# The second mixture of experts computed by blocks of scattered tokens instead of densely

**Profile.** The page is one execution under the profiler, slowest core; times in us unless marked ns, Lnnn a source line. Parts: engine busy times, 40 slices in busy tenths (PEclk is TensorE's granted clock), DMA queues, the critical chain, the costliest instruction groups (busy, mean ns, idle before and its releaser), DMA issues.

```text
span 885.0 us, 14115 instructions
## 1 busy us (share of the span) xinstructions
PE 766.8 (87%) x4534; PEld 544.9 (62%) x4534; DVE 656.2 (74%) x1188; ACT 362.2 (41%) x627; POOL 220.9 (25%) x220
## 2 busy tenths in 40 slices
PE   3997799998789999997668877787866999999997
PEld 1345466666668888886523433443445888888886
DVE  4996567675577777777779888888976666666665
ACT  2122233333422232222598787878863211211210
POOL 3750031240014344431500000000000344444440
PEclk9999699998589999999765555555556999999999
DMA  8200000000101111110069999888961011111111
GB/s 297 77 0 1 0 1 1 0 1 1 61 3 52 36 53 36 36 54 1 1 117 170 160 158 158 156 166 157 159 130 61 19 53 36 53 36 53 36 36 48
DMA packets 149043, 59.14 MB, mean 67 GB/s; under 512 B 137617, under 2 KB 143121, under 8 KB 149009
## 3 DMA queue, kind: packets, MB, share of 16 engines
q1 hardware_dynamic: 147904, 58.38, 30.5%
q10 hardware_dynamic: 1104, 0.34, 0.2%
HBM read 24.09 MB, written 1.05 MB: 28 GB/s over the span
## 4 chain that ended last, share of the span: by engine, by line
PE 61%; DVE 21%; issue 7%; ACT 4%; DMA 4%; DVEq 1%; POOL 0%; ACTq 0%; SPq 0%; POOLq 0%
PE psum L651 25%; PE psum L696 12%; DVE peaks L1511 11%; DMA area<-CT 3%; PE psum L788 2%; PE psum L687 2%; PE psum L487 2%; PE psum L813 2%; PE psum L523 2%; PE psum L574 2%; PE psum L488 2%; PE psum L490 2%; DMA keys<-in_conv 1%; PE psum L417 1%; PE psum L544 1%
## 5 line engine op out<-in xcount | busy, mean ns | idle before, releaser
L1635 POOL TENSOR_TENSOR wm_hi<-wm,unit 128x512 fp32r<-128x512 f32 x78 | 67.9, 871 | 482.0 <-PE psum L651 350.9
L1082 ACT ACTIVATE CT<-psum,nbias,qs 128x1024 int16<-128x1024 f32 x128 | 154.1, 1204 | 38.4 <-DVE nbias L1519 34.0
L788 PE MATMUL psum<-keys,area 96*128 96x512 bf16 x256 | 126.9, 599 | 42.8 <-ACT CT L1082 38.8
L1511 DVE TENSOR_REDUCE peaks<-psum 128x1 f32<-128x1024 f32 x128 | 155.6, 1216 | 8.9 <-PE psum L788 8.2
L651 PE MATMUL psum<-HT_hi,wm_hi 128*128 128x512 f32 x312 | 126.8, 406 | 0.2 <-ACT area L1038 0.2
L651 PE MATMUL psum<-HT_lo,wm_hi 128*128 128x512 f32 x312 | 124.9, 400 | 0.0
L651 PE MATMUL psum<-HT_hi,wm_lo 128*128 128x512 f32 x312 | 124.1, 398 | 0.0
L1038 ACT ACTIVATE area<-psum 128x512 f32<-128x512 f32 x78 | 46.4, 595 | 176.5 <-PE psum L651 176.5
L1416 DVE TENSOR_TENSOR area<-psum,area 128x512 f32<-128x512 f32 x78 | 53.9, 692 | 86.8 <-PE psum L651 64.9
L696 PE MATMUL psum<-wm_hi,hid_hi 128*128 128x256 f32 x312 | 101.6, 326 | 1.7 <-DVE hid_lo L1424 1.7
L802 PEld LDWEIGHTS psum<-VI,area 128*128 128x128 f16 x1024 | 56.7, 114 | 69.6 <-issue 61.7
(11 more groups left out here) (201 smaller groups left out, 1201.6 us busy)
## 6 DMA issues: line engine op xcount, KB each, us to landing
wm<-in_moe SPq DMA_DIRECT2D x39, 384.0 KB, 3.1
area<-CT SPq DMA_TRANSPOSE x128, 3.4
X<-in_x SPq DMA_DIRECT2D x1, 1024.0 KB, 8.2
CT<-in_ctxT SPq DMA_DIRECT2D x1, 1024.0 KB, 10.7
keys<-in_conv SPq DMA_DIRECT2D x1, 1024.0 KB, 13.9
out<-X SPq DMA_DIRECT2D x4, 256.0 KB, 2.2
rows<-in_rows SPq DMA_DIRECT2D x1, 792.0 KB, 12.8
wqkv<-in_wqkv SPq DMA_DIRECT2D x1, 768.0 KB, 8.7
```

Source lines behind the costliest of these rows:

```text
L788: last = mm(bank(logit_bank(n, h) + c), QS[:, u, :] if isinstance(u, int) else QS[:, bass.ds(u, 1), :].rearrange("p a c -> p (a c)"), KS[: ...
L1082: f(e16[:, h % 4, :], psum[:, at:at + 2, :].rearrange("p a n -> p (a n)"), ACT.Exp, bias=nbias[:, h % 4:h % 4 + 1], scale=qs[:, u:u + 1] i ...
L1511: red(peaks[:, h % 4:h % 4 + 1], psum[:, at:at + 2, :].rearrange("p a n -> p (a n)"), AX.X, ALU.max, negate=True).then_inc(peak_found, 1)
L1635: tt(wm_hi[:, slot, columns_], wm[:, slot, columns_], bass.AP(unit, 0, [[1, P], [0, n_]]), ALU.mult)\
```

**Timings so far.**

- the profiled execution's own time: 887.37 us
- span of the profile: 885.0 us
- TensorE busy: 766.8 us (87%)
- VectorE, ScalarE, GpSimd busy: 656.2, 362.2, 220.9 us
- gate and up matmuls of both mixtures (L651), three passes: 126.8 + 124.9 + 124.1 us
- down matmuls of both mixtures (L696), three passes: 101.6 + 88.0 + 88.0 us
- share of TensorE in the chain that ended last: 61%
- a tile's weights, 384 KB, from issue to landing: 3.1 us
- most that the DMA engines moved in a 2.75 us slice of the first 110 us: 397 GB/s

**Reference program.**

```python
def second_mixture(x, gate_w, cls_w, extra_scale, extra_bias, wg, wu, wd, sg, su, sd):
    xf = x.reshape(-1, 256)                                    # 1024 tokens, 14 experts of 176
    scores = softmax(abs(xf @ cls_w.T * silu(xf @ gate_w.T)))
    _, idx = top_k(scores + extra_bias, 2)
    w = take_along_axis(1.0 + scores * extra_scale, idx)
    combine = zeros((T, 14)).at[arange(T)[:, None], idx].add(w)
    g, u = silu(einsum('td,efd->etf', xf, wg)), einsum('td,efd->etf', xf, wu)
    o = einsum('etf,edf->etd', g * u, wd)
    y = einsum('etd,te->td', o, combine)
    z = silu(xf @ sg.T) * (xf @ su.T) @ sd.T                   # shared part of 352
    return y + z
```

**Patch.** The second mixture keeps its dense form only for the shared part: three tiles of hidden columns instead of 22 (the first has a piece of the last expert's columns, which a mask of rows sets to zero). The rest goes by expert. A matmul with a triangular matrix counts, for each token and each of its two experts, the earlier tokens of that expert; from this VectorE forms a slot number, each expert's slots beginning at a multiple of 128, and a list with the expert of each of 29 blocks. GpSimd scatters the rows of the tokens with 16 indirect transfers into a buffer in DRAM, which was filled with zeros earlier. For each block its rows and its own expert's weights are loaded, the rows are turned on TensorE, gate, up and down are single f32 matmuls, and the result is stored to DRAM. At the end 16 indirect transfers gather each token's two results, and VectorE adds them with their weights. Gate, up and down weights of the experts are first copied from DRAM to DRAM into a layout in which one expert is one slice. Everything for the blocks is written out in straight lines, without loops.

```diff
+TOPK = 2
+BLOCKS1 = TOPK * N // P + E1 - 1
+FE1 = tiles_of(E1, 0)
+DENSE1 = FT1 - E1 * F // P
+FH = F // 2
...
+        xbuf = nc.dram_tensor("rows_by_slot", (BLOCKS1, P, D), F32).ap()
+        ybuf = nc.dram_tensor("outs_by_slot", (BLOCKS1, P, D), F32).ap()
+        gu1 = nc.dram_tensor("gate_up_by_row", (P, 4, FE1 * P), F32).ap()
+        dn1 = nc.dram_tensor("down_by_row", (FE1 * P, D), F32).ap()
...
+            for g in range(4):
+                sp.dma_start(gu1[:, g, :].rearrange("p (f c) -> p f c", c=P),
+                             a["moe1"][0:FE1, :, g * P:(g + 1) * P].rearrange("f p c -> p f c")).then_inc(relaid, 16)
+            sp.dma_start(dn1.rearrange("(f p) n -> f p n", p=P), a["moe1"][0:FE1, :, 2 * D:3 * D]).then_inc(relaid, 16)
+            sp.wait_ge(zero_ready, 1)
+            sp.dma_start(xbuf.rearrange("u p n -> p u n"), bc(CT[:, 0, 0:D], BLOCKS1, 0)).then_inc(cleared, 16)
...
+            def dense_load(n):
+                nth = HELD[1][n % 2] + n // 2
+                sp.wait_ge(w_split[n % 2], 4 * nth)
+                sp.dma_start(wm[:, n % 2, :], a["moe1"][FT1 - DENSE1 + n, :, :]).then_inc(ld_wm[n % 2], 16)
+            def block_weights(b):
+                if b >= 5:
+                    sp.wait_ge(by_done, b - 4)
+                e = sp.value_load(blk_expert[0:1, b:b + 1], min_val=0, max_val=E1 - 1)
+                sp.dma_start(wgu[b % 5], gu1[:, :, bass.ds(e * F, F)]).then_inc(ld_blk[b % 5], 16)
+                sp.dma_start(wdn[b % 5], dn1[bass.ds(e * F, F), :].rearrange("(c p) n -> p c n", c=2))\
+                  .then_inc(ld_blk[b % 5], 16)
+            def block_rows(b):
+                if b >= 4:
+                    sp.wait_ge(bx_turned, b - 3)
+                sp.dma_start(xrow[b % 4], xbuf[b, :, :])\
+                  .then_inc(ld_xrow[b % 4], 16)
+            def block_out(b):
+                sp.wait_ge(by_ready, b + 1)
+                sp.dma_start(ybuf[b, :, :], yrow[b % 4])\
+                  .then_inc(y_sent[b % 4], 16)
+            def blocks():
+                sp.wait_ge(relaid, 80)
+                sp.wait_ge(blocks_ready, 1)
+                for b in range(5):
+                    block_weights(b)
+                sp.wait_ge(scattered, 16 * B * TOPK)
+                for b in range(3):
+                    block_rows(b)
+                for b in range(BLOCKS1):
+                    if b + 3 < BLOCKS1:
+                        block_rows(b + 3)
+                    if b and b + 4 < BLOCKS1:
+                        block_weights(b + 4)
+                    if b:
+                        block_out(b - 1)
+                block_out(BLOCKS1 - 1)
+            dense_load(0)
+            dense_load(1)
+            turn_probs()
+            dense_load(2)
+            blocks()
             for p in range(4):
                 sp.wait_ge(moe_used, 4 + p + 1)
...
+                def ranks():
+                    pe.wait_ge(masks_ready, 1)
+                    out_ = bank(7)[:, 0:(B + 1) * E1].rearrange("p (t e) -> p t e", e=E1)
+                    mm(out_, before[:, :], masks[:, :, :], start=True, stop=False, skip_group_check=True)
+                    for t in range(B):
+                        last = mm(out_[:, t + 1:B + 1, :], onesb[:, :], bc(masks[:, t, :], B - t, 0), start=False,
+                                  stop=(t == B - 1), skip_group_check=True)
+                    last.then_inc(ranks_done, 1)
+                def turn_block(b):
+                    pe.wait_ge(ld_xrow[b % 4], 16 * (b // 4 + 1))
+                    if b == 0:
+                        pe.wait_ge(silu_done, steps0 + 2 * DENSE1)
+                    else:
+                        pe.wait_ge(bx_ready, b)
+                    for k in range(KB):
+                        last = tr(bank(4)[:, k * P:(k + 1) * P], xrow[b % 4][:, k * P:(k + 1) * P], ident)
+                    last.then_inc(bx_turned, 1)
+                def block_hidden(b):
+                    pe.wait_ge(ld_blk[b % 5], 32 * (b // 5 + 1))
+                    pe.wait_ge(bx_ready, b + 1)
+                    if b >= 2:
+                        pe.wait_ge(bhid_ready, b - 1)
+                    elif b == 0:
+                        pe.wait_ge(su_done, steps0 + 2 * DENSE1)
+                    for g in range(2):
+                        for c in range(2):
+                            at = (g * 2 + c) * P
+                            for k in range(KB):
+                                last = mm(bank(5 + b % 2)[0:FH, at:at + P], wgu[b % 5][:, g * 2 + k, c * FH:(c + 1) * FH],
+                                          xTb[b % 3][:, k, :], start=(k == 0), stop=(k == 1))
+                    last.then_inc(gu_done, 1)
+                def block_down(b):
+                    pe.wait_ge(bhid_ready, b + 1)
+                    if b == 0:
+                        pe.wait_ge(blocks_ready, 1)
+                    else:
+                        pe.wait_ge(by_ready, b)
+                    for c in range(2):
+                        last = mm(bank(7)[:, 0:D], hidT[b % 3][:, c * P:(c + 1) * P], wdn[b % 5][:, c, :],
+                                  start=(c == 0), stop=(c == 1))
+                    last.then_inc(by_done, 1)
+                def dense_and_blocks():
+                    ranks()
+                    pe.wait_ge(router_in, 3)
+                    for n in range(4):
+                        mm(bank(n), zerob[0:1, 0:P], zerob[0:1, :], start=True, stop=False, skip_group_check=True)
+                    pe.wait_ge(ht_split, 4 * layer + 4)
+                    gate_up(0, 0, 0, 1)
+                    for n in range(DENSE1):
+                        for half in range(2):
+                            down(n, n // 2, n % 2, half)
+                            if n + 1 < DENSE1:
+                                gate_up(n + 1, (n + 1) // 2, (n + 1) % 2, half)
+                    turn_block(0)
+                    turn_block(1)
+                    block_hidden(0)
+                    for b in range(BLOCKS1):
+                        if b + 2 < BLOCKS1:
+                            turn_block(b + 2)
+                        if b + 1 < BLOCKS1:
+                            block_hidden(b + 1)
+                        block_down(b)
                 turn_rows(2 + 2 * layer, L, after=lambda p: route(p - 1) if p else None)
                 route(3).then_inc(router_done, 1)
                 pe.wait_ge(ht_split, 4 * layer + 2)
                 gate_up(0, 0, 0, 0)
-                if layer == 0:
-                    turn_values()
-                    pe.wait_ge(vi_ready, 2)
+                if layer:
+                    dense_and_blocks()
+                    return
+                turn_values()
+                pe.wait_ge(vi_ready, 2)
                 pe.wait_ge(comb_ready, layer + 1)
                 for t in range(B):
                     last = tr(bank16(3)[0:parts_, t * P:(t + 1) * P], cparts[:, t, 0:parts_], identb[:, :])
...
+            def block_columns(b):
+                act.wait_ge(bx_turned, b + 1)
+                if b >= 3:
+                    act.wait_ge(gu_done, b - 2)
+                f(xTb[b % 3], bank(4)[:, 0:2 * P].rearrange("p (k n) -> p k n", k=KB), ACT.Copy).then_inc(bx_ready, 1)
+            def block_silu(b):
+                act.wait_ge(gu_done, b + 1)
+                if b >= 2:
+                    act.wait_ge(bhid_ready, b - 1)
+                f(sgb[b % 2], bank(5 + b % 2)[0:FH, 0:2 * P], ACT.Silu).then_inc(bsilu_done, 1)
+            def block_out(b):
+                act.wait_ge(by_done, b + 1)
+                if b >= 4:
+                    act.wait_ge(y_sent[b % 4], 16 * (b // 4))
+                f(yrow[b % 4], bank(7)[:, 0:D], ACT.Copy).then_inc(by_ready, 1)
+            def block_outs():
+                block_columns(0)
+                block_columns(1)
+                block_silu(0)
+                for b in range(BLOCKS1):
+                    if b + 2 < BLOCKS1:
+                        block_columns(b + 2)
+                    if b + 1 < BLOCKS1:
+                        block_silu(b + 1)
+                    block_out(b)
...
+                if layer:
+                    for n in range(2 * DENSE1):
+                        silu(steps0 + n + 1, n % 2)
+                    block_outs()
+                    return
...
+            picks = (ra, rb)
+            tt(masks[:, 0:B, :], ra[:, :, :], rb[:, :, :], ALU.add).then_inc(masks_ready, 1)
+            def rank_tables():
+                link(tt(upto[:, :, :], bc(iota[:, 0:E1], E1, 0), bc(iota[:, 0:E1], E1, 1), ALU.is_le))
+                ranks = bank(7)[:, 0:(B + 1) * E1].rearrange("p (t e) -> p t e", e=E1)
+                dve.wait_ge(ranks_done, 1)
+                link(ts(nblk[:, 0, :], ranks[:, B, :], 1.0 / P, 0.5 - 1.0 / P + 0.5 / P, ALU.mult, ALU.add))
+                link(ts(nblk[:, 0, :], nblk[:, 0, :], ROUND, ROUND, ALU.add, ALU.subtract))
+                link(tt(blks[:, 0:E1, :], bc(nblk[:, 0, :], E1, 0), upto[:, :, :], ALU.mult))
```

(160 more changed lines are left out.)

**Effect.** The edit saved 5.2% of the run time.

The changed kernel takes 842.29 us (median of four, 840.3 to 843.72) against 888.42 us for the kernel before on the same chip: a ratio of 0.9477, 95% interval 0.9463 to 0.949, 5.2% faster. The profiled execution took 842.87 us; its span is 841.1 us.

The account below looks back on a forecast made before the run. The prediction took TensorE as the bound, busy 179.8 of 185 us from 700 us on. Terms: 889 - 169 - 4 + 93 + 7 + 3 + 24 + 4 = 847; forecast 848 us, between 812 and 895.

Parts of the forecast that it names:

- The tiles: Second mixture's dense part: 19 of 22 tiles of about 8.9 us go, -169 us.
- A block: Each of the 29 expert blocks: some 2.1 us of TensorE, about 3.2 us expected in all, +93 us together.
- Scatters: 16 scatters on GpSimd: should pass mostly under the three dense tiles, +3 us.
- Gathers and the end: End of kernel: 16 gathers at an assumed 1.5 us each, +24 us; last block's store and last landing, +4 us.
- Tables of slots against the old transposes: Some 20 small VectorE operations for the slot tables, +7 us; each token's transposed weights go, some -4 us.
- The ways to slower: Ways the whole kernel might become slower, chance 0.12; slow indirect transfers were called the strongest, giving 922 us.
- A lower clock: In the blocks: a clock of 0.55 would double TensorE's 2.1 us to 4.2, +29 us, still not slower.
- Indirect transfers of 4 us each: Scatters and gathers: 40 us more on the gathers, some 35 on the scatters, 922 us; strongest way to slower.

**Why the prediction was right.**

The forecast was 848 us with a range from 812 to 895 (its terms add up to 847); measured were 842.29 us. The main cause of the gain stands as forecast: 19 of the 22 dense tiles of the second mixture go, and TensorE bound them. In the two traces, from the first up matmul of the second half of the tokens in the first tile on, the tiles take 191.3 us before and 24.2 us after, 167.1 us less, and a kernel with the three dense tiles alone, without scatter, blocks and gathers, took 719.46 us against 887.55 us, 168.1 us less (some 3 us either way). The blocks and the gathers give back 122.8 us of it.

- **The tiles, -169 us forecast, -167.1 measured.** The time of a tile was taken from the chain of waits (2.75 + 1.43 us for each half of the tokens, and the spread of the weights), where matmuls that overlap are counted once. The mean times of single matmuls, which overlap, would have given more.
- **A block, 3.2 us forecast, 3.33 measured (96.6 us for 29).** The size was right and its make-up was not, so that the term came out is luck. The step that failed is TensorE's part: the forecast counted ten matmuls at 0.15 us and two at 0.28, 2.1 us. The trace has 2 turns, 16 gate and up and 4 down instructions in a block, since each of the eight gate and up products and of the two down products, f32 without a split, is two instructions; TensorE's floor, seen where nothing else held it, is 2.83 us. Of the rows it was read from, the one with 256 columns had four instructions for two products, and the one with 128 columns was of transposes, one instruction each. To this 1.1 us was added for the other engines and the transfers, where 0.5 us is what they add. The two errors cancelled.
- **What else holds a block.** The forecast named ScalarE, VectorE and the transfers. ScalarE and VectorE hardly stand in the chain of waits, only at the first block and in the last ones (from 801.8 us); what matters is SyncE, which the forecast did not name. It issues everything: one register load, two loads of weights, a store and a load of rows take about 3.1 us a block (9.35 us for three), in order, and the rows then land some 4.4 us later behind the weights of another block. With 8 gate and up instructions in a block instead of 16, 0.88 us less at full clock, the 96.8 us of blocks became only 1.4 us shorter: TensorE waited 18 us more for rows and had a lower clock for a part of the time. With constant experts, and so 2.1 us of work for SyncE, they fell by 5.7 us; both together by 12.1 us, and then the DMA engines were 0.95 busy. TensorE (2.83 us), SyncE (3.1 us) and, by their busy share, the transfers (0.81 of 3.33 us, 2.7) stand close together, so relieving one leaves the next. In the changed kernel a quarter of the gate and up weights brought the blocks to 87.4 us, but this took a round of SyncE from 3.21 to 2.88 us too, which could account for all of it, so bytes and issuing are not told apart there. With both other edits in place the quarter brought the blocks from 84.7 to 73.4 us, 2.5 us each, with the DMA engines 0.71 busy and rows still landing 4.0 to 5.0 us after their issue: what is left there is the way from TensorE over SyncE's issue to the landing and back. Whether loading the rows further ahead, or issuing from a second engine, would shorten it was not run.
- **Scatters, +3 us forecast, none seen.** The dense tiles took 24.2 us with the scatters beside them and 24.3 us without. The last scatter is issued at 710.5 us, and the first turn at 716.4 us does not wait for it.
- **Gathers and the end, +28 us forecast, 27.9 us measured from the last matmul to the end.** The 16 indirect transfers take 1.26 us each, where 1.5 had been assumed. The forecast did not take off the 4.1 us that the kernel before also had there, so the net is +23.8 us.
- **Tables of slots against the old transposes, +7 and -4 us forecast.** From the attention's last projection to the first up matmul of the second half of the tokens the kernel before needs 30.1 us (from 659.5) and the changed one 28.1 us (from 664.3): 2 us less, where the forecast had 3 us more. Six gate matmuls of the first tile (from 688.7 us) run beside the last of the tables in it. The 4.8 us by which the projection comes later are for the most part no cost of the change: the first mixture's first gate matmul comes at 239.9 us before and 243.0 us after, but at 239.9 us again in the kernel with constant experts, which has the changed kernel's code up to there. In the other profiles with that code the projection comes at 660.8 to 664.3 us. There is one trace of the kernel before, so whether the added work at the start costs the 1.3 us that are left stays open.
- **The ways to slower.** A lower clock did not come: 1.00 was granted in the blocks, with TensorE busy 25.9 of 30 us. It came when half of the gate and up matmuls were taken out and TensorE waited more: 0.79 in three stretches of 8 us. Indirect transfers of 4 us each did not come either.

**What to carry to other kernels.**

When an engine that is always busy works on mostly useless products, its time per unit of work, read from the chain of waits, is a good price for what is removed; the price of what comes in has to count instructions, not products, and in these traces an f32 product without a split is two of them. A loop of small blocks has an issuing engine as well: add up what it spends on one turn, and compare it with the compute and with the transfers before any one is called the limit. When such limits stand within half a microsecond a block, relieving one uncovers the next: here 1.4 and 5.7 us of 96.8 alone, 12.1 us both.

**What was not expected of the hardware.**

- An f32 product of 88 columns of weights with 128 moving columns took two instructions of 0.109 us each (1.75 us for 16), and the one with 256 two of 0.22 us (0.88 us for 4). The Trainium skill, FP8 and Floating Point Precision, section TensorE Precision Notes, says that true FP32 takes four passes through the array. In this trace one pass of a split product with 256 columns takes 0.12 us at full clock (1.43 us for 12), so an instruction of 0.22 us is about two passes and a product about four: the trace agrees.
- The indirect gather was steady, 0.95 to 1.06 us on GpSimd and 0.30 us to the next, one after the other; these are the first two (start, us, what, idle before):

```profile
815.57 0.98 POOL L1966 DMA_INDIRECT keys<-outs_by_slot,sloti  x1 [104.06 <-DMA outs_by_slot<-area]
816.85 0.97 POOL L1966 DMA_INDIRECT keys<-outs_by_slot,sloti  x1 [0.31 <-issue]
```

- SyncE's register load of one number takes 0.44 to 0.67 us in the chain, and about 0.9 to 1.1 us pass from its start to the first issue of weights behind it. The Trainium skill, DMA: Bandwidth & Descriptors, section Latency and other measured facts, gives a floor of about 600 ns for such a load; the trace shows loads of 0.44 us, below that floor, and here the measurement decides, while the whole step is longer.
